# Second attention: the value sums of a step run once per step instead of twice

## The chip, the cores and the metric

The kernel runs on one core of one Trainium2 chip. The metric is device time in microseconds (us): the median of three runs of the kernel before was 3219.13 us (3217.91 to 3226.62).

## The reference, cut to what matters

Two layers, each an attention and a feed-forward part that gates it. The change lies in the attention of the second layer: 8192 tokens in 4 batches of 2048, 16 heads of 16 dimensions, causal.

```python
att = jnp.einsum('bhtd,bhsd->bhts', q, k) * scale
att = jnp.where(causal[None, None], att, -jnp.inf)
att = jax.nn.softmax(att, axis=-1)
y = jnp.einsum('bhts,bhsd->bhtd', att, v)
```

## The kernel before, in words

The kernel has four phases one after the other: the first layer with the projections of the second, the second attention (`attend_phase`), the experts, and a last phase that combines their rows. Only the second attention is touched.

`attend_phase` goes through 16 groups (a batch and four of its heads). A group has 36 **steps**, listed in `steps`: for each of the four query quarters (512 queries, `qc`) the key tiles of 128 keys that it can see. Most steps are one key tile against 512 queries. At the end of each quarter stand the tiles on the diagonal: one of 512 columns with a mask, one step that packs a tile of 384 columns and one of 128, and one of 256 columns (the steps in `ends`: 2, 9, 20, 35). `starts` are the first steps of the quarters (0, 3, 10, 21).

Each step is done for the four heads. TensorE makes a **score** for each head (`open_keys`, L1621: keys by queries, f16, into one of three PSUM banks, `NST = 3`, `so`; on the diagonal also mask matmuls, L1582). ScalarE takes the exponential of each score bank into `ex` in SBUF (L1746), in order, four to a step. TensorE then adds the **value sums** (`values`, L1692: f32, the four heads side by side in strips of 32 columns of the array, into the fourth bank `ob`). When a quarter is done, ScalarE copies `ob` out (L1736), TensorE turns it (`turn_outputs`, L1654), and VectorE divides it.

Beside this runs the stream of **row items**: the largest score of each query has to be known before its quarter starts, so TensorE also makes the scores the other way round (`open_rows`, L1602, into two PSUM buffers, `NP1 = 2`), and VectorE reduces each buffer (L1784), takes the maximum over buffers (L1790), and after another turn on TensorE (`turn_maxima`, L1641) writes it as two f16 parts (L1797, L1799), which SP's DMA puts beside the queries.

Everything on TensorE stands in one hand-written order. A step is two **half-steps** (`half_step`): two scores each, a row item's two halves paired with them, then any further row items that are due; after each half-step `behind` puts the value sums that are due there. Three waits of this order matter:

- The score number v of a group waits until the exponential of number v - 3 has ended, since it takes its bank (L1618). The fourth score of a step therefore waits for the exponential of the first score of the same step.
- A row item waits until VectorE has reduced the item before the last (L1592; also L1639, L1647 for the turns).
- ScalarE waits before a step for the value sums of four steps back (L1742), and before the copy of `ob` for those of the quarter's last step (L1732).

Where value sums stand is the matter of the change. `parts_of` (L1423) cuts a step of 512 columns into two parts of 256 columns, and a step of two tiles into its tiles (384 and 128); the steps of 256 columns have one part. `places` (L1431) puts part i of step x behind half-step 2x + 3 + i: the first part behind the second half of step x + 1, the second part behind the first half of step x + 2. `parts_at` (L1433) finds what is due behind a half-step, of the group before and of this one; the loop at L1721 does what is left after the last group.

Of the kernel before, what the change touches and what calls it, by code (L numbers as in the profile page):

```python
# [34 lines left out]
SEG, DIL, BLK = 512, 8, 64  # L35
# [14 lines left out]
G = 4  # L50
NG = H // G
NGROUPS = B * NG
NQT = M // P
HW = 32
# [1251 lines left out]
def attend_phase(nc, io, dram, keep, soon):  # L1306


    with ExitStack() as ctx:
        def sb(name, shape, dt=F32):  # L1310
            return ctx.enter_context(nc.sbuf_tensor("at_" + name, shape, dt))
# [4 lines left out]
        NBUF, NE, NST, NP1 = 3, 4 * G, 3, 2  # L1316
# [7 lines left out]
        vs = sb("vs", [P, NBUF, NQT, G * HW])  # L1324
        ex = sb("ex", [P, NE, SEG])
# [11 lines left out]
        ob = so[:, NST, :]  # L1337
# [6 lines left out]
        steps = []  # L1344
# [7 lines left out]
        NS = len(steps)  # L1352
        NV = NS * G
        ends = [max(s for s in range(NS) if steps[s][0] == qc) for qc in range(SPB)]
        starts = [0] + [s + 1 for s in ends[:-1]]
# [34 lines left out]
        def slots(items):  # L1390
            work = np.cumsum([sum(w + HW for _, _, _, w in x[4]) if x[0] == "c" else 2 * P for x in items])
            return [min(u for u in range(2 * NS) if step_work[u + 1] * work[-1] >= w * step_work[-1]) for w in work]
# [27 lines left out]

        def parts_of(x):  # L1423
            tiles = steps[x][1]
            if len(tiles) == 2:
                return [[(kt, at, SEG - w, w)] for kt, at, w in tiles]
            kt, at, w = tiles[0]
            n = 1 if x in ends else 2
            return [[(kt, at + i * (w // n), SEG - w + i * (w // n), w // n)] for i in range(n)]

        places = [((x, i), 2 * x + 3 + i) for x in range(NS) for i in range(len(parts_of(x)))]  # L1431

        def parts_at(h):  # L1433
            return [x for x, at in places if at == h + 2 * NS], [x for x, at in places if at == h]

        counts = dict(s1=2 * RUN, mx=RUN, neg=SPB, mstep=SPB, m_in=G * PART * SPB, st=NV, ex=NV, pv=NS, oc=SPB,
                      y_out0=SPB // 2, y_out1=SPB // 2, rden=SPB)
# [3 lines left out]
        ev = Events(nc, ctx, "at", counts, {"m_in", "y_out0", "y_out1"})  # L1441
# [13 lines left out]
        def groups(e, body):  # L1455

            for g in range(NGROUPS):
                body(g, g % NBUF, (g + 1) // NBUF, g == 0, g + 1 < NGROUPS)

        with nc.Block() as block:  # L1460
# [115 lines left out]
            def _(pe):  # L1576
# [67 lines left out]
                def turn_outputs(g, n, items, k):  # L1644
                    _, back, qc = items[k] if k < len(items) else ("o", 0, SPB - 1)
                    at = n + k
                    ev.wait(pe, "mx", g, at + 1 - NP1)  # L1647
                    if back > g:
                        last = pe.transpose(p1[:, at % NP1, 0, 0:P], ident[:], ident[:])
                    else:  # L1650
                        ev.wait(pe, "oc", g - back, qc + 1)
                        for t in range(TT):
                            cols = slice(t * P, (t + 1) * P)
                            last = pe.transpose(p1[:, at % NP1, 0, cols], osb[:, qc % 2, cols], ident[:])  # L1654
                    last.then_inc(ev.sem["s1"], 2)
# [23 lines left out]
                            for k in due_now[1:]:  # L1679
                                rows_alone(g, r, use, g, LEAD, items, k)  # L1680

                def values(g, r, x, i):

                    qc = steps[x][0]
                    if i == 0:
                        ev.wait(pe, "ex", g, G * x + G)
                        if x in starts:
                            ev.wait(pe, "oc", g, qc)
                    parts = parts_of(x)
                    for kt, at, q0, w in parts[i]:  # L1690
                        for h in range(G):
                            last = pe.matmul(ob[h * HW:(h + 1) * HW, q0:q0 + w], vs[:, r, kt, h * HW:(h + 1) * HW],  # L1692
                                             ex[:, (G * x + h) % NE, at:at + w], start=(kt == 0 and i == 0),
                                             stop=(x in ends), skip_group_check=True)
                    if i == len(parts) - 1:
                        ev.done(last, "pv")


                def behind(g, r, h, first):
                    carried, own = parts_at(h)  # L1700
                    for x in [] if first else carried:
                        values(g - 1, (r - 1) % NBUF, *x)
                    for x in own:
                        values(g, r, *x)

                def group(g, r, use, first, more):
                    items = run if more else tail
                    for s in range(NS):
                        if s in starts:
                            ev.wait(pe, "m_in", g, G * PART * (steps[s][0] + 1))  # L1710
                        for p in range(PAIRS):
                            half_step(g, r, use, s, p, first, items, due(2 * s + p, more))
                            behind(g, r, 2 * s + p, first)
# [4 lines left out]
                    rows_alone(0, 0, 0, 0, 0, lead, k)  # L1718
                pe.wait_ge(lifted, 16 * 2 * NBUF)
                groups(pe, group)  # L1720
                for x, at in places:  # L1721
                    if at >= 2 * NS:
                        values(NGROUPS - 1, (NGROUPS - 1) % NBUF, *x)
                turn_outputs(NGROUPS - 1, LEAD, tail, len(tail))

            @block.scalar
# [29 lines left out]
            def _(dve):  # L1756
# [19 lines left out]
                def stream_item(g, it, n, items, k):  # L1776
                    item = items[k] if k < len(items) else ("o", 0, SPB - 1)
                    at = n + k
                    ev.wait(dve, "s1", it, 2 * at + 2)
                    if item[0] == "c":  # L1780
                        _, ahead, qc, p, parts = item
                        for i, (qt, ch, to, w) in enumerate(parts):
                            row = qc * TT * G + p * TT + qt % TT
                            last = dve.tensor_reduce(best[:, row:row + PAIRS * TT + 1:PAIRS * TT, ch], p1[:, at % NP1, :, to:to + w],  # L1784
                                                     AX, ALU.max)
                        ev.done(last, "mx")
                        if closes(items, k):
                            ev.wait(dve, "mx", it, at + 1)
                            rows = slice(qc * TT * G, (qc + 1) * TT * G)
                            ev.done(dve.tensor_reduce(negmax[:, rows], best[:, rows, 0:qc + 1], AX, ALU.max, negate=True), "neg")  # L1790
                    elif item[0] == "o":
                        normalise(g, p1[:, at % NP1, 0, :], item[1], item[2])
                    else:
                        _, ahead, qc = item
                        src = p1[0:QROWS, at % NP1, 0, 0:P]
                        ev.wait(dve, "m_in", g + ahead, G * PART * qc)
                        ev.done(dve.tensor_scalar(mT[:, 0], src, 1.0 / LIFT, None, ALU.mult), "mstep")  # L1797
                        ev.wait(dve, "mstep", g + ahead, qc + 1)
                        dve.scalar_tensor_tensor(out=mT[:, 1], in0=src, scalar=1.0 / LIFT, in1=mT[:, 0],  # L1799
                                                 op0=ALU.mult, op1=ALU.subtract).then_inc(ev.sem["mx"], 1)  # L1800
# [472 lines left out]
def build(nc, io, out):  # L2273
    with ExitStack() as ctx:
        dram = {name: nc.dram_tensor("s_" + name, shape, dt, kind="Internal").ap() for name, shape, dt in SCRATCH}
        keep = {name: ctx.enter_context(nc.sbuf_tensor("keep_" + name, shape, dt)) for name, shape, dt in (
            ("mark", [P, TOPK, NT], I32), ("dest", [P, TOPK, NT], I32), ("gate", [P, TOPK, NT], F32), ("exp_scale", [P, 1], F32))}
        layers_phase(nc, io, dram, keep)
        with ExitStack() as over:
            soon = FirstLoads(nc, over, io, dram)  # L2280
            attend_phase(nc, io, dram, keep, soon)
            last = LastLoads(nc, over, io, dram, soon)
            experts_phase(nc, io, dram, soon, last)
            combine_phase(nc, io, dram, keep, out, last)
# [65 lines left out]
```

## Time and profile before

| | |
|---|---|
| median of three runs | 3219.13 us (3217.91 to 3226.62) |
| span of the profiled execution | 3214.5 us |
| TensorE busy with matmuls | 2893.3 us (90%) |
| VectorE busy | 2555.0 us (79%) |
| ScalarE busy | 2044.4 us (64%) |
| mean granted TensorE clock | 0.971 |
| second attention, first to last exponential | 822.0 to 2306.7 us |

The span runs from the first to the last instruction of one profiled execution; the median is 4.6 us above it. A busy share is over all four phases. Matmuls are pipelined and the ends of their records are modelled, so what a matmul costs is read from the starts of what follows it, not from its length. In the rows, PE is TensorE, PEld its weight loads, DVE is VectorE, ACT is ScalarE; `x8` behind a row is the number of instructions merged into it, and the square brackets tell how long the engine was idle before it and what ended that. One f32 value matmul of the program shows as two records.

### The profile page before, as it was taken

What the parts mean: (1) busy time and instruction counts of PE and PEld (TensorE: products, weight loads), DVE (VectorE), ACT (ScalarE), POOL (GpSimd) and SP (SyncE); (2) the same over time, 40 slices, a digit from 0 to 9 for tenths busy, and PEclk for the clock granted to TensorE, in tenths of its full rate; (3) what the DMA queues carried; (4) which work ended last, traced back from release to release, by engine and by line L of the source; (5) the groups of instructions that cost most, each with busy time, mean ns of one, the idle gap of its engine ahead of it and who ended that gap; (6) DMA issues with size and microseconds to landing.
All of it is one profiled execution on the core that took longest, in us unless ns stands there. A gap on an engine that the chain in (4) does not pass through costs nothing. (4 is left out here: it accounts for less than half of the span.)

```text
span 3214.5 us, 66525 instructions
## 1 busy us (share of the span) xinstructions
PE 2893.3 (90%) x26519; PEld 1757.1 (55%) x26520; DVE 2555.0 (79%) x3560; ACT 2044.4 (64%) x3430; POOL 674.3 (21%) x1035
## 2 busy tenths in 40 slices
PE   5888888872899999999999999999899999999987
PEld 3555555550334443344344434434388888888975
DVE  4888888877899999999999999999265665666567
ACT  2555555540699999999999999999732232333234
POOL 1333333341222322000000000000132343332300
PEclk9999999985899999999999999999999999999999
DMA  2223333325223112222220122202121222212349
GB/s 76 69 86 89 88 91 93 93 86 102 51 55 54 36 24 54 54 54 53 54 53 17 43 54 54 53 22 87 52 68 34 71 80 73 68 42 70 103 150 309
DMA packets 252583, 230.21 MB, mean 72 GB/s; under 512 B 60908, under 2 KB 234988, under 8 KB 252012
## 3 DMA queue, kind: packets, MB, share of 16 engines
q1 hardware_dynamic: 235896, 192.32, 22.9%
q0 software_dynamic: 16384, 33.64, 3.3%
q8 instruction: 215, 3.52, 0.5%
q14 instruction: 88, 0.72, 0.1%
HBM read 124.21 MB, written 101.06 MB: 70 GB/s over the span
## 5 line engine op out<-in xcount | busy, mean ns | idle before, releaser
L1746 ACT ACTIVATE at_ex<-at_so,keep_exp_scale 128x512 f32<-128x512 f32 (+1 forms) x2304 | 1336.3, 679 | 203.6 <-PE at_so L1582 115.8
L1784 DVE TENSOR_REDUCE at_best<-at_p 128x2 f32<-128x1024 f32 (+3 forms) x1280 | 1284.5, 1060 | 111.1 <-PE at_p L1602 80.9
L1621 PE MATMUL at_so<-at_qs,at_ks 50*128 50x512 f16 (+3 forms) x2560 | 734.3, 352 | 33.0 <-ACT at_ex L1746 32.6
L1602 PE MATMUL at_p<-at_ks,at_qs 48*128 48x512 f16 (+3 forms) x2560 | 681.4, 358 | 50.6 <-DVE at_best L1784 49.4
L1692 PE MATMUL at_so<-at_ex,at_vs 128*32 128x256 f32 (+2 forms) x8704 | 697.2, 392 | 0.0
L2020 ACT ACTIVATE e_hh<-e_hb,e_b1now 128x512 fp32r<-128x512 f32 x256 | 176.4, 689 | 519.0 <-PE e_hb L1954 504.6
L1621 PEld LDWEIGHTS at_so<-at_qs,at_ks 50*128 50x128 f16 x2560 | 208.2, 93 | 517.6 <-ACT at_ex L1746 339.4
L1257 POOL DMA_INDIRECT e_xg<-s_xn,e_token x128 | 143.4, 1121 | 1359.5 <-DVE e_token L1252 1235.0
L1984 PE MATMUL e_ob<-e_w2h,e_hh 128*128 128x256 f32 x1024 | 295.3, 288 | 15.1 <-DVE e_og L2091 15.1
L1986 PE MATMUL e_ob<-e_w2h,e_hl 128*128 128x256 f32 x1024 | 291.8, 285 | 0.0
L1985 PE MATMUL e_ob<-e_w2l,e_hh 128*128 128x256 f32 x1024 | 291.7, 285 | 0.0
L1692 PEld LDWEIGHTS at_so<-at_ex,at_vs 128*32 128x32 f32 x8704 | 171.5, 108 | 195.5 <-issue 139.2
L1602 PEld LDWEIGHTS at_p<-at_ks,at_qs 48*128 48x128 f16 x2560 | 204.4, 93 | 103.7 <-DVE at_best L1784 94.6
L2074 DVE TENSOR_SCALAR e_h<-e_hb,e_b1now 128x512 f32<-128x512 f32 x256 | 190.9, 746 | 56.3 <-ACT e_hh L2020 50.2
L2091 DVE TENSOR_TENSOR e_og<-e_ob,e_b2now 128x256 f32<-128x256 f32 x128 | 53.7, 424 | 227.8 <-PE e_ob L1986 227.4
L1984 PEld LDWEIGHTS e_ob<-e_w2h,e_hh 128*128 128x128 f32 x1024 | 198.5, 194 | 16.9 <-DVE e_og L2091 16.5
L1952 PE MATMUL e_hb<-e_xh,e_w1h 128*128 128x512 f32 x512 | 200.7, 392 | 6.8 <-DVE e_xl L2043 3.7
L1953 PE MATMUL e_hb<-e_xl,e_w1h 128*128 128x512 f32 x512 | 200.3, 391 | 0.0
L1954 PE MATMUL e_hb<-e_xh,e_w1l 128*128 128x512 f32 x512 | 200.1, 391 | 0.0
L1985 PEld LDWEIGHTS e_ob<-e_w2l,e_hh 128*128 128x128 f32 x1024 | 198.7, 194 | 0.0
L1986 PEld LDWEIGHTS e_ob<-e_w2h,e_hl 128*128 128x128 f32 x1024 | 198.5, 194 | 0.0
L2077 DVE TENSOR_TENSOR e_hl<-e_h,e_hh 128x512 fp32r<-128x512 f32 x256 | 177.2, 692 | 8.8
(267 smaller groups left out, 4498.6 us busy)
## 6 DMA issues: line engine op xcount, KB each, us to landing
s_v<-a_v SPq DMA_DIRECT2D x64, 256.0 KB, 3.0
s_qk<-a_part SPq DMA_DIRECT2D x128, 128.0 KB, 2.4
at_vs<-s_v SPq DMA_DIRECT2D x32, 512.0 KB, 10.3
s_eo<-at_empty SPq DMA_DIRECT2D x16, 1024.0 KB, 7.6
e_w<-w SPq DMA_DIRECT2D x16, 1024.0 KB, 7.7
f_rows<-s_eo SPq DMA_DIRECT2D x32, 512.0 KB, 8.0
at_qs<-s_qk SPq DMA_DIRECT2D x96, 128.0 KB, 4.4
at_ks<-s_qk SPq DMA_DIRECT2D x96, 128.0 KB, 7.2
```

The source lines that it names most:

```text
L1602: last = pe.matmul(out, qs[rows, buf, p, qt * P:(qt + 1) * P], ks[rows, buf, p, ch * SEG:ch * SEG + w], start=True, stop=ch != qc)
L1621: last = pe.matmul(so[:, v % NST, at:at + w], ks[rows, r, p, kt * P:(kt + 1) * P], qs[rows, r, p, q0:q0 + w], start=True, stop=not diag)
L1692: last = pe.matmul(ob[h * HW:(h + 1) * HW, q0:q0 + w], vs[:, r, kt, h * HW:(h + 1) * HW], ex[:, (G * x + h) % NE, at:at + w], start=(kt == ...
L1746: ev.done(act.activation(ex[:, v % NE, 0:width], so[:, v % NST, 0:width], ACT.Exp, scale=keep["exp_scale"][:, 0:1]), "ex")
L1784: last = dve.tensor_reduce(best[:, row:row + PAIRS * TT + 1:PAIRS * TT, ch], p1[:, at % NP1, :, to:to + w], AX, ALU.max)
L1952: pe.matmul(out, ah, bh, start=(j == 0), stop=False)
L1953: pe.matmul(out, ah, bl, start=False, stop=False)
L1954: last = pe.matmul(out, al, bh, start=False, stop=(j == len(pairs) - 1))
L1984: pe.matmul(out, high, w2h[:, u, m, :], start=(m == 0), stop=False)
L1985: pe.matmul(out, high, w2l[:, u, m, :], start=False, stop=False)
L1986: last = pe.matmul(out, low, w2h[:, u, m, :], start=False, stop=(m == HC - 1))
L2074: ev.done(dve.tensor_scalar(h[:, m % 2], hb[:, m % NH, :], b1now[:, u, m:m + 1], 0.0, ALU.add, ALU.max), "hraw")
```

## The change

The parts are gone. The value sums of step x stand as a whole behind half-step 2x + 3, that is behind the four scores of step x + 1, with 512 columns in one matmul per head (two tiles: 384 and 128 one after the other). Nothing stands behind the first half-step of a step any more.

```diff
-        def parts_of(x):
-            tiles = steps[x][1]
-            if len(tiles) == 2:
-                return [[(kt, at, SEG - w, w)] for kt, at, w in tiles]
-            kt, at, w = tiles[0]
-            n = 1 if x in ends else 2
-            return [[(kt, at + i * (w // n), SEG - w + i * (w // n), w // n)] for i in range(n)]
-
-        places = [((x, i), 2 * x + 3 + i) for x in range(NS) for i in range(len(parts_of(x)))]
-
-        def parts_at(h):
-            return [x for x, at in places if at == h + 2 * NS], [x for x, at in places if at == h]
+        LAG = 3
+
+        def summed_at(h):
+            return [x for x in range(NS) if 2 * x + LAG == h + 2 * NS], [x for x in range(NS) if 2 * x + LAG == h]
...
-                def values(g, r, x, i):
+                def values(g, r, x):
 
-                    qc = steps[x][0]
-                    if i == 0:
-                        ev.wait(pe, "ex", g, G * x + G)
-                        if x in starts:
-                            ev.wait(pe, "oc", g, qc)
-                    parts = parts_of(x)
-                    for kt, at, q0, w in parts[i]:
+                    qc, tiles = steps[x]
+                    ev.wait(pe, "ex", g, G * x + G)
+                    if x in starts:
+                        ev.wait(pe, "oc", g, qc)
+                    for kt, at, w in tiles:
                         for h in range(G):
-                            last = pe.matmul(ob[h * HW:(h + 1) * HW, q0:q0 + w], vs[:, r, kt, h * HW:(h + 1) * HW],
-                                             ex[:, (G * x + h) % NE, at:at + w], start=(kt == 0 and i == 0),
+                            last = pe.matmul(ob[h * HW:(h + 1) * HW, SEG - w:SEG], vs[:, r, kt, h * HW:(h + 1) * HW],
+                                             ex[:, (G * x + h) % NE, at:at + w], start=(kt == 0),
                                              stop=(x in ends), skip_group_check=True)
-                    if i == len(parts) - 1:
-                        ev.done(last, "pv")
+                    ev.done(last, "pv")
...
-                for x, at in places:
-                    if at >= 2 * NS:
-                        values(NGROUPS - 1, (NGROUPS - 1) % NBUF, *x)
+                for x in range(NS):
+                    if 2 * x + LAG >= 2 * NS:
+                        values(NGROUPS - 1, (NGROUPS - 1) % NBUF, x)
```

## Rows read from the trace of the kernel before

**Rows 1.** The view of one source line, the exponential: first and last start, waiters.

```profile
L1746 ACT ACTIVATE at_ex<-at_so,keep_exp_scale x2304: 465/687/894, 822.0 to 2306.7; 128x512 f32<-128x512 f32 x176, 128x256 f32<-128x256 f32 x16
...
  PEld at_so L1621: 339.4, 841
```

**Rows 2.** Busy time of each engine in 50 us inside the second attention.

```profile
core 0: us, PE busy (x) PEld busy (x) DVE busy (x) ACT busy (x) POOL busy (x), PEclk, DMA share, GB/s
1650.00:1700.00 50.00, 47.54 (x633) 21.00 (x629) 45.63 (x51) 46.49 (x84) 0.00 (x0) 1.00 0.40 83
```

**Rows 3.** Timeline of ScalarE, sixth group: first exponentials of steps 12, 13, 14.

```profile
1320.42 0.69 ACT L1746 ACTIVATE at_ex<-at_so,keep_exp_scale 128x512 f32<-128x512 f32 x1 [0.28 <-PE at_so L1621]
...
1322.71 0.70 ACT L1746 ACTIVATE at_ex<-at_so,keep_exp_scale 128x512 f32<-128x512 f32 x1
...
1324.99 0.74 ACT L1746 ACTIVATE at_ex<-at_so,keep_exp_scale 128x512 f32<-128x512 f32 x1
```

**Rows 4.** Timeline of TensorE in steps 12 and 13: half-steps of two scores and values.

```profile
1321.05 0.39 PE L1621 MATMUL at_so<-at_qs,at_ks 50*128 50x512 f16 x1
...
1321.28 0.38 PE L1621 MATMUL at_so<-at_qs,at_ks 50*128 50x512 f16 x1
1321.58 0.64 PE L1692 MATMUL at_so<-at_ex,at_vs 128*32 128x256 f32 x8
1322.15 0.39 PE L1621 MATMUL at_so<-at_qs,at_ks 50*128 50x512 f16 x1
...
1323.26 0.39 PE L1621 MATMUL at_so<-at_qs,at_ks 50*128 50x512 f16 x1
```

**Rows 5.** Timeline of VectorE over the same steps.

```profile
1320.68 5.74 DVE L1784 TENSOR_REDUCE at_best<-at_p 128x2 f32<-128x1024 f32 x5
```

**Rows 6.** Timeline of TensorE, steps 2 and 3: value runs of 384 and 128 columns.

```profile
1295.39 0.85 PE L1692 MATMUL at_so<-at_ex,at_vs 128*32 128x384 f32 x8
1296.18 0.39 PE L1621 MATMUL at_so<-at_qs,at_ks 50*128 50x512 f16 x1
...
1296.71 0.42 PE L1692 MATMUL at_so<-at_ex,at_vs 128*32 128x128 f32 x8
1297.07 0.39 PE L1621 MATMUL at_so<-at_qs,at_ks 50*128 50x512 f16 x1
```

**Rows 7.** Timeline of ScalarE in steps 10 and 11: the copy, then four exponentials.

```profile
1317.23 0.60 ACT L1736 ACTIVATE at_osb<-at_so 128x512 f32<-128x512 f32 x1
1317.73 2.41 ACT L1746 ACTIVATE at_ex<-at_so,keep_exp_scale 128x512 f32<-128x512 f32 x4
```

**Rows 8.** Timeline of TensorE, step 11: fourth score, values, turn, next first score.

```profile
1318.46 0.39 PE L1621 MATMUL at_so<-at_qs,at_ks 50*128 50x512 f16 x1 [0.42 <-ACT at_ex L1746]
1318.78 0.64 PE L1692 MATMUL at_so<-at_ex,at_vs 128*32 128x256 f32 x8
1319.35 0.66 PE L1654 MATMUL at_p<-at_ident,at_osb 128*128 128x128 f32 x4
1319.94 0.39 PE L1621 MATMUL at_so<-at_qs,at_ks 50*128 50x512 f16 x1
```

**Rows 9.** Timeline of TensorE, step 33 (on the diagonal): fourth score, values, next score.

```profile
1375.35 0.38 PE L1621 MATMUL at_so<-at_qs,at_ks 50*128 50x512 f16 x1
...
1375.72 0.64 PE L1692 MATMUL at_so<-at_ex,at_vs 128*32 128x256 f32 x8
1376.29 0.33 PE L1621 MATMUL at_so<-at_qs,at_ks 50*128 50x384 f16 x1
```

**Rows 10.** Timeline of ScalarE: first exponentials of steps 33 and 34.

```profile
1374.49 0.69 ACT L1746 ACTIVATE at_ex<-at_so,keep_exp_scale 128x512 f32<-128x512 f32 x1
...
1376.90 0.69 ACT L1746 ACTIVATE at_ex<-at_so,keep_exp_scale 128x512 f32<-128x512 f32 x1
```

**Rows 11.** Timeline of TensorE, step 15: a row item alone, then values.

```profile
1328.74 0.28 PE L1602 MATMUL at_p<-at_ks,at_qs 48*128 48x256 f16 x2 [0.18 <-DVE at_best L1784]
...
1329.01 0.64 PE L1692 MATMUL at_so<-at_ex,at_vs 128*32 128x256 f32 x8
1329.58 0.39 PE L1621 MATMUL at_so<-at_qs,at_ks 50*128 50x512 f16 x1
```

**Rows 12.** Timeline of TensorE, step 26: the turn of maxima between two value runs.

```profile
1356.47 0.38 PE L1621 MATMUL at_so<-at_qs,at_ks 50*128 50x512 f16 x1
1357.46 0.30 PE L1641 MATMUL at_p<-at_ident,at_negmax 128*128 128x128 f32 x1 [0.61 <-issue]
1357.69 0.64 PE L1692 MATMUL at_so<-at_ex,at_vs 128*32 128x256 f32 x8
1358.26 0.39 PE L1621 MATMUL at_so<-at_qs,at_ks 50*128 50x512 f16 x1
```

More of the change, by code:

```diff
@@ L1680, in half_step @@
                                 rows_alone(g, r, use, g, LEAD, items, k)
-                def values(g, r, x, i):
-                    qc = steps[x][0]
-                    if i == 0:
-                        ev.wait(pe, "ex", g, G * x + G)
-                        if x in starts:
-                            ev.wait(pe, "oc", g, qc)
-                    parts = parts_of(x)
-                    for kt, at, q0, w in parts[i]:
+                def values(g, r, x):
[4 more added lines that the diff above has]
+                    for kt, at, w in tiles:
                         for h in range(G):
-                            last = pe.matmul(ob[h * HW:(h + 1) * HW, q0:q0 + w], vs[:, r, kt, h * HW:(h + 1) * HW],
-                                             ex[:, (G * x + h) % NE, at:at + w], start=(kt == 0 and i == 0),
+                            last = pe.matmul(ob[h * HW:(h + 1) * HW, SEG - w:SEG], vs[:, r, kt, h * HW:(h + 1) * HW],
+                                             ex[:, (G * x + h) % NE, at:at + w], start=(kt == 0),
                                              stop=(x in ends), skip_group_check=True)
-                    if i == len(parts) - 1:
-                        ev.done(last, "pv")
+                    ev.done(last, "pv")
                 def behind(g, r, h, first):
-                    carried, own = parts_at(h)
+                    carried, own = summed_at(h)
                     for x in [] if first else carried:
-                        values(g - 1, (r - 1) % NBUF, *x)
+                        values(g - 1, (r - 1) % NBUF, x)
                     for x in own:
-                        values(g, r, *x)
+                        values(g, r, x)
                 def group(g, r, use, first, more):
```

## The prediction

> **What bounds the kernel now.** I first read the line view of the exponential, to see how long the touched phase lasts: 2304 exponentials start between 822.0 and 2306.7 us [rows 1], so a group of 144 takes 92.8 us and a mean step 2.58 us. The same view says that score loads on TensorE waited 841 times for an exponential [rows 1]: the three score banks matter. The busy times of 50 us in the middle come next: TensorE 47.5, ScalarE 46.5, VectorE 45.6, with the clock granted in full, 2.4 GHz [rows 2]. No engine has more than a tenth to spare, so the bound must be read step by step from the timelines.
>
> In a plain step the first exponentials of three neighbouring steps start 2.29 and 2.28 us apart [rows 3] with no idle row between: ScalarE paces, at 0.57 us an exponential. VectorE is as near: five reductions in 5.74 us, the last of about 1.22 [rows 5], are one per 1.13 us, 2.26 for the two of a step. TensorE is just below: its half-steps start at 1321.05, 1322.15, 1323.26 [rows 4], 1.11 us each, 2.21 a step. So in a plain step TensorE has only 0.07 us of slack, but it is not what ends the step.
>
> **What the change does to TensorE's own work.** A value run costs what lies between its start and the next score's: 0.36 us for 128 columns, 0.79 for 384 [rows 6], 0.57 for 256 [rows 4]. That is 0.21 us per 128 columns and 0.14 fixed. A run of 512 columns is not in the trace; by that line it costs 1.00 us. Its bounds are 0.85 (no fixed part) and 1.14 (two runs of 256); the three rows lie on one line, so I take 1.00. Two runs become one, saving 0.14. A second saving is the change from scores to values: a score follows a score by 0.23 us, values follow the second score by 0.30 [rows 4] (0.32 in [rows 8]); once less per step saves 0.08. TensorE's own work falls from 2.21 to 0.69 + 0.31 + 1.00 = 2.00 us in a plain step. 32 of the 36 steps carry such runs.
>
> The Trainium skill's page "TensorEngine Tiling (Array Packing)", section "Key Properties", says that changing the tiling mode drains TensorE; scores and value sums use different modes. The 0.30 against 0.23 and the fixed 0.14 agree. By that rule alone, with TensorE as the bound, 0.22 us x 32 x 16 = 113 us would be gained; that is the first rival.
>
> **What the change does to the loop through ScalarE.** TensorE issues in order, and there are three score banks. The fourth score of a step waits for the exponential of its first; step 11 shows it: that exponential starts at 1317.73 [rows 7], lasts 0.69 [rows 3], and the score starts at 1318.46, released by it [rows 8], 0.04 to 0.05 after its end. The value run starts 0.32 later (1318.78), and only behind it can the next step's first score start, whose exponential starts 0.48 after it (1319.94 [rows 8] to 1320.42 [rows 3]). So from first exponential to first exponential there is a closed loop: 0.69 + 0.05 + 0.31 + run + 0.48. Now, with half a step's values in that place, it is 1.53 + 0.57 = 2.10 us, under the 2.28 of ScalarE, and hidden. With the whole run it is 1.53 + 1.00 = 2.53 us. That is above all three engines' work, so each plain step lengthens by 0.25 us, ScalarE idles 0.25, and TensorE waits half a microsecond before its fourth score. The first half-step loses its run, but that helps nothing: its scores fill the banks earlier, and the fourth still waits for the same exponential.
>
> **The sum over a group's 36 steps**, each class by this loop or by its own limit:
>
> - 10 plain steps (6, 12 to 14, 24, 25, 27, 28, 30, 31): +0.25 each, +2.5.
> - Steps 1, 4, 11, 22: the chain fourth score, values, turn of the output, next first score is already serial [rows 8]; the run in it grows from 0.57 to 1.00: +0.43 each, +1.7.
> - Steps 15 and 29: a lone row item waits for VectorE, then come values, then the next step [rows 11]; again +0.43, and about 0.04 for a later reduction: +0.9.
> - Steps 0, 3, 10, 21: four exponentials and the copy of the output, 4 x 0.57 and the 0.50 from 1317.23 to 1317.73 [rows 7], 2.77 us; the run behind them is one of 256 columns as before: 0.
> - 12 steps on the diagonal, next to it, or with one masked row item (2, 5, 8, 9, 17, 18, 20, 23, 32 to 35): masks lengthen two terms. Step 33: values 0.37 after the fourth score, next exponential 0.61 after its score [rows 9, 10]: 0.69 + 0.05 + 0.37 + 1.00 + 0.61 = 2.72 against 2.41 now [rows 10], +0.31. Steps of 256 columns have shorter exponentials and come out about 0.1 longer; 5 and 23 hardly change. Together I estimate +1.7, bounds 0.9 and 2.5.
> - Steps 7, 16, 19, 26: the first half-step stalls for VectorE. In step 26 the turn of the maxima waits until 1357.46 and a value run stands between it and the next score at 1358.26 [rows 12]. Taking that run out lets the second half-step start 0.57 earlier; the longer run at the end costs 0.43. If TensorE sets the end, each gains 0.22; if VectorE's reductions do, it loses up to 0.43. I take +0.03, nearer the gain, since the longer steps before let VectorE catch up: +0.1, bounds -0.9 and +1.7.
>
> Sum: +6.9 us a group, and 16 groups make +111 us. The last group has few row items in its second half, but the loop holds without them. Made against the profiled span of 3214.5 us that gives 3325; the median of the runs lies 4.6 above the span, so 3330.
>
> **Other things touched.** Weight loads of values fall by almost half; they are inside the run's fixed part. The run's end is announced half a step earlier, but its waiters (ScalarE four steps on, the copy at a quarter's end, SP's load of a later group) do not wait for that part now. SP and POOL issue the same DMAs. The other three phases only move.
>
> **Rivals.**
>
> 1. *TensorE is the bound: faster.* Its busy time is the highest in [rows 2]; saving 0.22 us in 32 steps would give 3219 - 113 = 3106, and half of that with stalls in the way 3160. It decides if the fourth score finds a free bank, so that the loop isn't closed. Against it: [rows 3] show no idle ScalarE, and [rows 8] the wait itself. With every other stall gone, the loop leaves 21 x 2.53 + 7 x 2.71 + 4 x 2.77 + 4 x 2.27 = 92.3 us a group (2.27: the loop with a 0.47 exponential, the shortest in [rows 1], and its score ready 0.04 sooner) against 92.8 now: at most 9 us to gain. Chance 0.03.
> 2. *The stalls repay it: no change.* The same floor, 92.3 to 93.3 us a group, if the stalled steps shrink by all that the plain ones grow: 3211 to 3227. Against it: in [rows 8] and [rows 11] the value run stands behind the stall, not beside it. Chance 0.04.
> 3. *Part is repaid.* Steps 7, 16, 19, 26 at their low bound and the 12 mixed ones at 0.9: +5 us a group and less, 3235 to 3285. Chance 0.12.
> 4. *The long run costs more.* At 1.14 us instead of 1.00, 32 x 16 x 0.14 = 72 us more: 3402; also if VectorE falls behind because its second item now comes late in the step. Chance 0.06.
>
> **Numbers.** The forecast case, 3285 to 3380, has 0.75. The range 3270 to 3380 takes in the upper part of rival 3 and part of 4. About 0.3% (10 us) is what a measurement of this kernel can tell from no change. Faster has 0.03; slower has the forecast, rivals 3 and 4, 0.93; the rest is 0.04.
>
> **What would show it.** Right: plain steps 2.53 us apart; ScalarE idle about 0.25 us before each step's first exponential, released by a score; the fourth score released by an exponential, and a value run with 1.00 us to the next score; steps 1, 4, 11, 22 longer by 0.4. Wrong: plain steps still at 2.28, a fourth score that starts right behind the third, or a run of 512 columns far from 1.00 us.

## The result, and the profile after

The changed kernel takes 3358.93 us (median of four runs, 3354.65 to 3360.15) against 3219.97 us before in the same comparison: a ratio of 1.0426, 95% interval 1.0412 to 1.044. It is 139 us slower; 111 had been predicted.

The view of the exponential's line shows where (first row: durations, first and last start; second row: who waited for it):

```profile
L1735 ACT ACTIVATE at_ex<-at_so,keep_exp_scale x2304: 466/687/743, 825.4 to 2444.7; 128x512 f32<-128x512 f32 x176, 128x256 f32<-128x256 f32 x16
...
  PEld at_so L1613: 645.8, 1105
```

The second attention now lasts 1619.3 us from first to last exponential, against 1484.7 [rows 1]: 134.6 of the 143.9 us by which the span grew (3358.4 against 3214.5). Score loads now waited 645.8 us for an exponential, against 339.4. All three engines are less busy in 50 us of the middle, at the full 2.4 GHz, where they had 47.5, 45.6 and 46.5 us [rows 2]:

```profile
core 0: us, PE busy (x) PEld busy (x) DVE busy (x) ACT busy (x) POOL busy (x), PEclk, DMA share, GB/s
1700.00:1750.00 50.00, 43.74 (x448) 16.61 (x448) 43.10 (x50) 43.13 (x75) 0.00 (x0) 1.00 0.08 15
```

When everything gets less busy and the time grows, no engine's work is the bound: a chain of waits is. The first exponentials of the plain steps 12, 13 and 14 of the sixth group (timeline of ScalarE, one row of each) answer to [rows 3]:

```profile
1365.54 5.78 ACT L1735 ACTIVATE at_ex<-at_so,keep_exp_scale 128x512 f32<-128x512 f32 x9 [0.70 <-PE at_so L1613]
...
1368.09 0.69 ACT L1735 ACTIVATE at_ex<-at_so,keep_exp_scale 128x512 f32<-128x512 f32 x1
...
1370.63 0.69 ACT L1735 ACTIVATE at_ex<-at_so,keep_exp_scale 128x512 f32<-128x512 f32 x1
```

2.55 and 2.54 us apart, where it was 2.29 and 2.28. The first row merges nine exponentials: a record of 0.69 us reaches over the pace of 0.57, so a quarter of a microsecond in which ScalarE had nothing to start shows as a gap of about 0.12, which this view merges. The loop itself, on TensorE in step 12 (fourth score, value run, next first score):

```profile
1366.29 0.39 PE L1613 MATMUL at_so<-at_qs,at_ks 50*128 50x512 f16 x1
...
1366.61 1.07 PE L1682 MATMUL at_so<-at_ex,at_vs 128*32 128x512 f32 x8
1367.60 0.39 PE L1613 MATMUL at_so<-at_qs,at_ks 50*128 50x512 f16 x1
```

From the exponential at 1365.54: its end and the wait put the fourth score at 1366.29 (0.75), the values follow at 0.32, the run costs 0.99, and the next first exponential starts 0.49 after its score, at 1368.09. Sum 2.55. In step 11 the wait itself stands in the row, as in [rows 8], and the run of values behind it has grown from 0.57 to 1.00:

```profile
1363.16 0.39 PE L1613 MATMUL at_so<-at_qs,at_ks 50*128 50x512 f16 x1 [0.42 <-ACT at_ex L1735]
1363.47 1.07 PE L1682 MATMUL at_so<-at_ex,at_vs 128*32 128x512 f32 x8
1364.47 0.66 PE L1646 MATMUL at_p<-at_ident,at_osb 128*128 128x128 f32 x4
```

The sixth group lengthened by 7.87 us, 92.85 to 100.72, by the classes of the prediction (each the sum of differences between first exponentials in the two traces):

| class of steps | predicted | measured, sixth group |
|---|---|---|
| 10 plain | +2.5 | +2.71 |
| 4 with a turn of the output behind the run | +1.7 | +1.72 |
| 2 with a lone row item ahead of the run | +0.9 | +0.97 |
| 4 with the copy of the output | 0 | -0.06 |
| 12 mixed | +1.7 (0.9 to 2.5) | +2.21 |
| 4 stalled in the first half-step | +0.1 (-0.9 to +1.7) | +0.32 |

One thing was not in the prediction's sum at all. In seven of the 16 groups a step next to an output turn took 1.4 to 1.5 us more (step 4 of groups 1, 8, 9, 12, 13, 14, step 22 of the last), counting groups from 1. Two stretches of step 4, first in the sixth group, then in the ninth, show why; the column after POOL's is the granted clock:

```profile
1343.90:1345.90 2.00, 2.00 (x17) 0.65 (x13) 1.64 (x3) 1.29 (x4) 0.00 (x0) 1.00 1.11 143
...
1648.00:1650.00 2.00, 2.00 (x10) 0.41 (x3) 1.09 (x1) 1.09 (x2) 0.00 (x0) 0.50 1.06 131
```

And TensorE in the ninth group:

```profile
1647.41 0.39 PE L1613 MATMUL at_so<-at_qs,at_ks 50*128 50x512 f16 x1 [0.55 <-ACT at_ex L1735]
...
1647.72 1.93 PE L1682 MATMUL at_so<-at_ex,at_vs 128*32 128x512 f32 x8
1649.59 1.11 PE L1646 MATMUL at_p<-at_ident,at_osb 128*128 128x128 f32 x4
1650.64 0.59 PE L1613 MATMUL at_so<-at_qs,at_ks 50*128 50x512 f16 x1
```

The clock was granted at 1.2 GHz there, so the same run cost 1.87 us instead of 1.00, and the turn 1.05 instead of 0.59. In the two microseconds before, TensorE had made only scores, with waits between them (so it had in the sixth group). Seven times about 1.5 is some 11 us. The kernel before has one such fall too, beside step 22 of its last group, which took 0.34 us more than in the other groups (granted clock 0.50 from 2276.2 to 2279.4 us); so some 10 us are new.

### The profile page after: what moved, and what is told of

Read it like the earlier page. It is cut to its first block and busy times, and to the rows that moved or that the text cites. A ratio compares the mean times of both kernels' runs of the same rounds, so it can differ in the third digit from the quotient of the medians.

```text
span 3358.4 us, 59357 instructions
## 1 busy us (share of the span) xinstructions
PE 2902.9 (86%) x22935; PEld 1711.4 (51%) x22936; DVE 2573.7 (77%) x3560; ACT 2057.8 (61%) x3430; POOL 675.6 (20%) x1035
## 5 line engine op out<-in xcount | busy, mean ns | idle before, releaser
L1773 DVE TENSOR_REDUCE at_best<-at_p 128x2 f32<-128x1024 f32 (+3 forms) x1280 | 1304.0, 1060 | 185.2 <-PE at_p L1594 124.8
L1613 PE MATMUL at_so<-at_qs,at_ks 50*128 50x512 f16 (+3 forms) x2560 | 720.5, 351 | 145.6 <-ACT at_ex L1735 141.7
L1594 PE MATMUL at_p<-at_ks,at_qs 48*128 48x512 f16 (+3 forms) x2560 | 716.4, 359 | 81.2 <-DVE at_best L1773 78.6
L1682 PE MATMUL at_so<-at_ex,at_vs 128*32 128x512 f32 (+3 forms) x5120 | 593.5, 545 | 0.0
L1613 PEld LDWEIGHTS at_so<-at_qs,at_ks 50*128 50x128 f16 x2560 | 203.3, 93 | 694.8 <-ACT at_ex L1735 645.8
L1594 PEld LDWEIGHTS at_p<-at_ks,at_qs 48*128 48x128 f16 x2560 | 197.5, 93 | 171.9 <-DVE at_best L1773 133.9
L1574 PE MATMUL at_p<-at_identb,at_key_mask 64*128 64x64 bf16 x2048 | 181.5, 191 | 0.0
```

The lines of the kernel that those rows point to most:

```text
L1594: last = pe.matmul(out, qs[rows, buf, p, qt * P:(qt + 1) * P], ks[rows, buf, p, ch * SEG:ch * SEG + w], start=True, stop=ch != qc)
L1613: last = pe.matmul(so[:, v % NST, at:at + w], ks[rows, r, p, kt * P:(kt + 1) * P], qs[rows, r, p, q0:q0 + w], start=True, stop=not diag)
L1682: last = pe.matmul(ob[h * HW:(h + 1) * HW, SEG - w:SEG], vs[:, r, kt, h * HW:(h + 1) * HW], ex[:, (G * x + h) % NE, at:at + w], start=(kt ...
```

## The experiments

"Plain steps" below are steps 12 to 14 of the sixth group, by first exponentials. The kernel before took 3213.7 to 3216.2 us beside them. Experiment 8 was run five times, the others once each.

**1. Both halves late.** The runs of 256 columns stay, both behind half-step 2x + 3.

```diff
-        places = [((x, i), 2 * x + 3 + i) for x in range(NS) for i in range(len(parts_of(x)))]
+        places = [((x, i), 2 * x + 3) for x in range(NS) for i in range(len(parts_of(x)))]
```

> The kernel before with its two runs of 256 columns kept, but both behind half-step 2x + 3. Loop theory (first exponential, fourth score, value run, next first score): what counts is how much value work stands between the fourth score and the next first score; two runs one behind the other take 1.00 to 1.14 us, so plain steps become 2.53 to 2.67 us and the time 3355 to 3430 us. Rival (the matmul of 512 columns itself is what costs): plain steps stay 2.28 us and the time about 3220.

Measured: 3357.93 us, plain steps 2.55. Timeline of TensorE, value run and next score:

```profile
1370.66 1.07 PE L1692 MATMUL at_so<-at_ex,at_vs 128*32 128x256 f32 x16
1371.66 0.39 PE L1621 MATMUL at_so<-at_qs,at_ks 50*128 50x512 f16 x1
```

The place alone makes the whole slowdown; the matmul of 512 columns has no part in it: a group without a fall of the clock took 100.85 us here and 100.72 in the changed kernel. (That the totals agree to 1 us is in part luck: the second attention took 9 us more here, in part by more falls, and the rest of the kernel 11 us less.) Two runs of 256 next to each other also cost 1.00 us, so the 0.14 saved comes neither from fewer matmuls nor from fewer weight loads: it goes with the change from scores to values and back, made once instead of twice. That agrees with the rule of the Trainium skill weighed in the prediction ("TensorEngine Tiling (Array Packing)", "Key Properties": a change of tiling mode drains TensorE).

**2. The whole run at another place**, behind the second score.

```diff
-        LAG = 3
+        def place(x):
+            return 2 * x + (3 if x in ends else 4)
...
-            return [x for x in range(NS) if 2 * x + LAG == h + 2 * NS], [x for x in range(NS) if 2 * x + LAG == h]
+            return [x for x in range(NS) if place(x) == h + 2 * NS], [x for x in range(NS) if place(x) == h]
...
-                    if 2 * x + LAG >= 2 * NS:
+                    if place(x) >= 2 * NS:
```

> The whole run of 512 columns moved to the place of the old second part, behind the first half-step of step x + 2 (steps of 256 columns keep theirs). Loop theory: any score waits for the exponential of three scores before, so a whole run between any two scores closes the same loop of four scores: 0.43 + 0.69 + 0.05 + 0.31 + 1.00 = 2.48 us for a plain step, and a time of 3300 to 3365. Rival (it is the place, behind the fourth score with a bare first half-step, that costs): plain steps 2.28, time at or under 3230.

Measured: 3318.0 us, plain steps 2.52, 2.48 and 2.48. So the second place is not free either: with three banks, the score ahead of the run waits for the exponential of three scores before. By that order the two places left, behind the first and the third score, would not be free, but they were not run. The 0.06 less fits the wait for the value sums that ScalarE has ahead of a step's first exponential and not ahead of the others.

**3. Half the columns.** From the second group on, steps of one tile sum 256 of their 512 columns; half of those value sums is left out.

```diff
+                    if g > 0 and tiles[0][2] == SEG:
+                        tiles = [(tiles[0][0], SEG // 2, SEG // 2)]
```

> The changed kernel, but from the second group on a step of one tile sums only the last 256 of its 512 columns, so half of those value sums is left out; order and place stay. Loop theory: 1.53 + 0.57 = 2.10 us falls under ScalarE's 2.28, so plain steps are 2.28 again and the time 3150 to 3230. Rival (four scores in a row starve ScalarE or VectorE, whatever the run's length): plain steps stay above 2.45 and the time above 3300.

Measured: 3276.03 us, above the expected time, though the plain steps are as expected (ScalarE's timeline, first exponentials of steps 13 and 14):

```profile
1344.25 0.70 ACT L1737 ACTIVATE at_ex<-at_so,keep_exp_scale 128x512 f32<-128x512 f32 x1
...
1346.53 0.74 ACT L1737 ACTIVATE at_ex<-at_so,keep_exp_scale 128x512 f32<-128x512 f32 x1
```

2.28 us: four scores in a row starve nobody once the run behind them is short. The total missed because TensorE was granted 1.2 GHz in stretches of up to 82 us; the largest is in the last group:

```profile
2305.00:2380.00 75.00, 58.86 (x343) 20.49 (x344) 7.46 (x11) 49.79 (x82) 12.59 (x11) 0.50 0.08 22
```

The three groups from the second on without such a stretch took 92.4 us, near the 92.85 before the change; the other twelve took some 50 us more than that together. Without these 50 us the time would be some 3225, inside the expectation. Why the clock fell is open.

**4. Parts of 384 and 128 columns**, each in the place that the halves have before.

```diff
-            return [[(kt, at + i * (w // n), SEG - w + i * (w // n), w // n)] for i in range(n)]
+            if n == 2:
+                return [[(kt, 0, 0, SEG - P)], [(kt, SEG - P, SEG - P, P)]]
+            return [[(kt, at, SEG - w, w)]]
```

> The kernel before, with the two parts of a step cut as 384 and 128 columns instead of 256 and 256; the work on TensorE is the same. Loop theory: the longer part gives 1.53 + 0.79 = 2.32 us, just over ScalarE's 2.28, so plain steps are 2.32, the four steps with a turn of the output behind the run are 0.2 longer, and the time is 3240 to 3275. Rival (TensorE's work is what counts): 3220. Rival (the time goes with the longest run in proportion, half-way to the change): 3289, plain steps 2.41.

Measured: 3240.73 us, plain steps 2.33: the loop 1.53 + 0.79, just above ScalarE's pace, and not half-way. With 256, 384 and 512 columns the plain step is 2.28, 2.33, 2.54 us: flat until the loop passes 2.28, then, by these three points, one for one.

**5 and 6. One exponential shorter.** From the second group on, one head's exponential takes 256 of 512 columns (the rest of that head is left out): the first head in 5, the third in 6. The same work is taken off ScalarE.

```diff
-                            ev.done(act.activation(ex[:, v % NE, 0:width], so[:, v % NST, 0:width], ACT.Exp, scale=keep["exp_scale"][:, 0:1]), "ex")
+                            cut = SEG // 2 if g > 0 and h == 0 else width
+                            ev.done(act.activation(ex[:, v % NE, 0:cut], so[:, v % NST, 0:cut], ACT.Exp, scale=keep["exp_scale"][:, 0:1]), "ex")
```

> The changed kernel; from the second group on the exponential of the first head takes only 256 of the 512 columns (the rest of that head is left out). Loop theory: only the first exponential is in the loop; 0.47 us instead of 0.69 gives plain steps of 2.31 us and a time of 3235 to 3275 us. Rival (ScalarE's total work with the bursts sets the step): the same gain as with any other head.

> The same cut at the third head instead of the first, so the same work is taken off ScalarE. Loop theory: the third exponential is not in the loop, plain steps stay at 2.53 to 2.55 us and the time at 3330 to 3360. Rival (ScalarE's total work): plain steps 2.31 and the time as with the first head.

Measured: 3299.32 us with plain steps of 2.41, 2.33 and 2.33 for the first head; 3350.49 us with plain steps of 2.54 for the third. First exponentials of steps 13 and 14, the third head's kernel:

```profile
1362.68 0.69 ACT L1736 ACTIVATE at_ex<-at_so,keep_exp_scale 128x512 f32<-128x512 f32 x1 [0.34 <-PE at_so L1613]
1365.22 0.69 ACT L1736 ACTIVATE at_ex<-at_so,keep_exp_scale 128x512 f32<-128x512 f32 x1 [0.34 <-PE at_so L1613]
```

With the third one cut ScalarE only idles longer (0.34); with the first one cut steps 13 and 14 lose 0.21 us each. So it is the first exponential's length, not ScalarE's work, that sets the step. Step 12, the first behind an output turn, loses only 0.13: there the row item paired with the third score waits 0.55 us for VectorE's division of the outputs (L1763 of the first head's kernel), and the fourth score stands behind it.

The first head's total missed its range (3235 to 3275): the steps with stalls for VectorE did not shrink, and the last group ran mostly at 1.2 GHz (0.50 granted from 2316 us on) and took 16.8 us more than in the changed kernel. Without these 16.8 us it would still be some 7 us above the range. The third head's last group was slowed in the same way, by 15.4 us, so the 51 us between the two kernels do not come from it.

**7. Reductions of half width** (half the keys left out of the maxima), in the changed kernel.

```diff
-                            last = dve.tensor_reduce(best[:, row:row + PAIRS * TT + 1:PAIRS * TT, ch], p1[:, at % NP1, :, to:to + w],
+                            last = dve.tensor_reduce(best[:, row:row + PAIRS * TT + 1:PAIRS * TT, ch], p1[:, at % NP1, :, to:to + w // 2],
```

> The changed kernel with VectorE's reductions over half the width of each row item (the other half of the keys is left out of the maxima). Loop theory: VectorE is not in the loop, plain steps stay at 2.53 to 2.55 us; only the steps where a row item or a turn waits for a reduction (7, 10, 15, 16, 19, 26, 29) get shorter, 0.4 to 0.9 us each, some 4 us a group: 3285 to 3315. Rival (VectorE falls behind because its second item comes late): plain steps go back to 2.3 and the time to 3220 to 3250.

Measured: 3287.03 us, plain steps 2.54. VectorE is not in the loop; the steps with stalls shrank (26 from 3.51 to 2.96, 19 from 3.54 to 3.00), but by 0.27 to 0.55 us each and 3.2 us a group, not the 0.4 to 0.9 and 4 expected. The total has a gain in it that the expectation did not name: the first exponential started at 806.5 us, 19 us earlier than in the changed kernel and 12.7 or more earlier than in experiments 1 to 6.

**8. Values ahead of the lone row items**, in the kernel before: the part due behind a half-step runs while a lone row item would wait for VectorE.

```diff
-                def half_step(g, r, use, s, p, first, items, due_now):
+                def half_step(g, r, use, s, p, first, items, due_now, sums):
...
                         if e == 1:
+                            sums()
                             for k in due_now[1:]:
...
-                            half_step(g, r, use, s, p, first, items, due(2 * s + p, more))
-                            behind(g, r, 2 * s + p, first)
+                            half_step(g, r, use, s, p, first, items, due(2 * s + p, more), lambda: behind(g, r, 2 * s + p, first))
```

> The kernel before with one order changed: the value part due behind a half-step is issued before that half-step's lone row items and turns of maxima instead of after them, so that it runs while those wait for VectorE. If value runs cost only where they stand on a chain, the steps 15 with 16, 29 with 30, and 7 gain 0.25 to 0.5 us each, 19 and 26 nothing (their next row item waits for VectorE anyway): about 1 us a group, 3195 to 3212 us. Rival (stalls only move to the next wait for VectorE): 3219, no change.

Measured over five rounds: 3206.0 us against 3216.23, ratio 0.9963, 95% interval 0.995 to 0.9977: 10 us, or 0.4%, faster than the kernel before, and so faster than both. Step 29's lone item (timeline of TensorE) now follows the values with no wait for VectorE; in [rows 11] a like item waited first, and the values stood behind it:

```profile
1363.34 0.64 PE L1693 MATMUL at_so<-at_ex,at_vs 128*32 128x256 f32 x8
1363.91 0.28 PE L1602 MATMUL at_p<-at_ks,at_qs 48*128 48x256 f16 x2
```

Steps 29, 15 and 7 gained 0.44, 0.34 and 0.25 us (means of 13 groups); the steps behind the first two gave back 0.11 and 0.09, where the stall reappears at the next row item; 19 and 26 did not move.

**9 and 10. What paces a plain step before.** The kernel before with the third exponential short (9, cut as in 6), and with the reductions short as well (10, cut as in 7).

> The kernel before, with the third head's exponential at 256 of 512 columns from the second group on (the rest left out). If ScalarE paces the plain steps of before with VectorE and TensorE just below, taking 0.2 us a step off ScalarE gains only what separates it from VectorE: plain steps 2.26 us instead of 2.28, and a time of 3195 to 3215 from the steps with the copy of the output. Rival (ScalarE paces alone): plain steps 2.10.

> As the run before, and the reductions of VectorE over half the width of each row item as well (half of the keys left out of the maxima). With both taken away TensorE's own order is left: plain steps 2.21 to 2.22 us, and a time of 3120 to 3170, mostly from the steps that wait for a reduction. Rival (the loop through the first exponential already paces before): plain steps would stay at 2.28.

Measured: 3201.52 us and 3122.83 us, plain steps 2.22 in both. So ScalarE paced these three steps, as read, and with it relieved they fall to TensorE's own 2.21, below the 2.26 expected from VectorE. But the 0.19 us that they gain in experiment 9 is lost again in step 15, whose lone row item now waits 0.30 us for VectorE, against 0.18 in [rows 11]. VectorE's reductions run without a break through steps 12 to 15, before (first row) as in experiment 9 (second row; third row, the item on TensorE):

```profile
1320.68 9.20 DVE L1784 TENSOR_REDUCE at_best<-at_p 128x2 f32<-128x1024 f32 x8
...
1316.81 9.13 DVE L1785 TENSOR_REDUCE at_best<-at_p 128x2 f32<-128x1024 f32 x8
...
1324.86 0.28 PE L1602 MATMUL at_p<-at_ks,at_qs 48*128 48x256 f16 x2 [0.30 <-DVE at_best L1785]
```

Steps 12 to 15 together took 9.65 us before, 9.64 in experiment 9 and 9.16 in experiment 10, where the reductions are short. So over the four steps VectorE held the pace. What experiment 9 gained, 0.75 us in the sixth group, came mostly from steps 0, 3 and 21, with the copy of the output (0.21 each), as expected.

## Why the prediction was right, and where it was off

- **The loop** (0.69 + 0.05 + 0.31 + run + 0.48 = 2.53 us a plain step) held: 2.54 to 2.55 measured. Experiments 3 and 4 changed its run and 5 its exponential, and the plain steps followed; 1, 2 and 6 left its terms or closed it elsewhere, and the steps stayed long, as it said.
- **The run of 512 columns at 1.00 us**, extended from three rows, held (0.99 to 1.00).
- **The serial steps** (+0.43 each with the turn, +0.47 with the lone item) held: +1.72 for four and +0.97 for two.
- **ScalarE as the pace before** held for a single plain step, and **VectorE as near** held more strongly than it was put: over steps 12 to 15 VectorE is the limit (experiment 9), since a few steps can run ahead of it only until a row item has to wait.
- **The mixed steps** were sized too small, 1.7 against 2.21, still inside their bounds; so were the stalled ones (0.1 against 0.32) and the plain ones (2.5 against 2.71; steps 6 and 24 came out 0.06 longer than the other eight). In the stalled steps the lean toward a gain was wrong for three of four: step 16 gained the 0.22, but 7, 19 and 26 grew by 0.12, 0.32 and 0.12. Together these make 7.87 instead of 6.9 us a group: 15 of the 33 us by which the span's growth (143.9) passes the 111 of the sum.
- **The clock** was named only at full grant; the falls in the second attention were no term of the sum; the new ones, some 10 us, are 10 more of the 33.
- **"The other three phases only move"**: they took 9.3 us more (825.4 against 822.0 us ahead of the first exponential, 913.7 against 907.8 behind the last). In experiments 1 to 6 the two were 819.2 to 824.5 and 907.2 to 912.9 us, so part of it may be spread. Its cause is open. With it the three shares come to 1 to 2 us more than the 33; the first and the last group, which grew by less than 7.87 beside their falls, make that up.
- **The rival of a TensorE bound**, 113 us faster, fell as its condition said: the saving on TensorE is real (two joined runs cost 1.00 us instead of 1.14, experiment 1), and is spent waiting for the fourth score's bank.

## What to carry to other kernels

When an in-order engine fills a ring of n buffers for another, a block of other work that it puts between two fills is added to a loop of one consumer latency, one producer latency and that block (here the ring had three banks, and the loop closed once every four scores). Work it out before joining blocks, since joining saves the fixed part once and can make the loop longer by all that was joined on. A split block cost nothing here as long as the loop with the longer piece stayed under the slowest engine's pace: with 256 columns it did, with 384 just not. And a block that the next instructions do not wait for belongs ahead of one that is known to stall (10 us in experiment 8).

## What the runs showed of the hardware

TensorE's granted clock was not safe in a phase where it is busy nearly throughout (43.7 of 50 us in the window above). After the change it fell to 1.2 GHz beside step 4 in six groups, while the same step in the other ten was granted 2.4 GHz; the sixth and the ninth group had the same instructions and waits ahead of it. In experiment 3 it stayed at 1.2 GHz over 75 us in which matmuls were recorded for 58.9. The last group of experiment 5, which differs from the changed kernel by shorter exponentials alone, had 1.2 GHz from 2316 us to its end at 2385 us and took 114.3 us against 97.5, first to last exponential; in experiment 6 it took 112.9, with 1.2 GHz at its end too. So a kernel with less work can lose time through the clock; experiments 7, 9 and 10, with less work as well, had only stretches under 4 us before their last exponential in that phase. What makes the difference is open.
